# Shared weight pieces for the first four output tiles, more warm-up matmuls, and y stores by quarters

**Profiler page.** One profiled execution on the slowest core, in us unless ns is written; L12 is line 12 of the kernel. 1 busy time (PEld: TensorE's weight loads), 2 busy tenths in 40 slices (PEclk: granted clock), 3 DMA queues, 4 the chain that ended last, 5 costly groups with the idle time before them and its releaser, 6 DMA issues.

```text
span 364.9 us, 3962 instructions; the slowest of 8 cores (357.6 to 364.9 us)
## 1 busy us (share of the span) xinstructions
PE 350.3 (96%) x1501; PEld 286.8 (79%) x1501; DVE 228.3 (63%) x328; ACT 127.9 (35%) x174; POOL 55.4 (15%) x60
## 2 busy tenths in 40 slices
PE   5899999999999999999999999999999797999995
PEld 4777888888888888888888888888888566888884
DVE  2385535547245162451489999976687859976564
ACT  3373422333223132221243445454341315444410
POOL 5243222111121111211032005000000011010000
PEclk9699999999999999999999999999999898999999
DMA  7975931322323323233352886553419994331005
GB/s 190 258 245 161 264 115 61 114 83 93 115 65 110 96 77 117 65 108 111 97 190 68 238 217 126 114 168 118 143 40 162 262 285 144 116 117 57 0 31 202
DMA packets 13780, 48.72 MB, mean 134 GB/s; under 512 B 1696, under 2 KB 1824, under 8 KB 13632
## 3 DMA queue, kind: packets, MB, share of 16 engines
q1 hardware_dynamic: 8928, 30.50, 30.4%
q0 software_dynamic: 4832, 17.96, 16.3%
HBM read 44.26 MB, written 4.19 MB: 133 GB/s over the span
## 4 chain that ended last, share of the span: by engine, by line
PE 81%; DMA 13%; DVE 3%; issue 1%; SPq 0%; ACT 0%; POOL 0%; DVEq 0%; POOLq 0%; ACTq 0%
PE bank L656 43%; PE bank L748 12%; PE bank L749 12%; PE bank L750 12%; DMA w_raw<-w1T 6%; DMA x_raw<-xT 6%; PE bank L667 2%; DMA w_start<-w0T,index 2%; PE bank L676 1%; DVE c L559 1%; DVE w_lo L543 1%; DVE s L537 0%; DVE w_raw L525 0%; DVE w_lo L485 0%; DVE w_raw L526 0%
## 5 line engine op out<-in xcount | busy, mean ns | idle before, releaser
L656 PE MATMUL bank<-x_hi,w_hi 128*128 128x512 f32 x256 | 101.3, 396 | 3.8 <-ACT w_hi L404 3.2
L656 PE MATMUL bank<-x_lo,w_hi 128*128 128x512 f32 x256 | 100.7, 393 | 0.0
L656 PE MATMUL bank<-x_hi,w_lo 128*128 128x512 f32 x256 | 98.5, 393 | 0.0
L748 PE MATMUL bank<-w_hi,x_hi 128*128 128x512 f32 x224 | 89.1, 398 | 4.9 <-DVE w_lo L543 4.9
L749 PE MATMUL bank<-w_hi,x_lo 128*128 128x512 f32 x224 | 88.3, 394 | 0.0
L750 PE MATMUL bank<-w_lo,x_hi 128*128 128x512 f32 x224 | 88.1, 393 | 0.0
L429 ACT ACTIVATE w_hi<-w_raw 128x512 fp32r<-128x512 f32 x96 | 57.2, 626 | 85.1 <-DVE w_raw L526 41.3
L543 DVE TENSOR_TENSOR w_lo<-w_raw,w_hi 128x512 fp32r<-128x512 f32 x96 | 63.6, 693 | 18.2 <-ACT w_hi L429 18.0
L485 DVE TENSOR_TENSOR w_lo<-w_raw,w_hi 128x1024 fp32r<-128x1024 f32 x28 | 34.3, 1224 | 46.0 <-ACT w_hi L404 46.0
L404 ACT ACTIVATE w_hi<-w_raw 128x1024 fp32r<-128x1024 f32 x28 | 29.7, 1059 | 90.2 <-PE bank L656 83.5
L656 PEld LDWEIGHTS bank<-x_hi,w_hi 128*128 128x128 f32 x256 | 48.9, 191 | 15.6 <-issue 3.6
(11 more groups left out here) (46 smaller groups left out, 181.1 us busy)
## 6 DMA issues: line engine op xcount, KB each, us to landing
w_raw<-w1T SPq DMA_DIRECT2D x16, 768.0 KB, 6.4
w_raw<-w1T SPq DMA_DIRECT2D x16, 512.0 KB, 4.4
y<-c SPq DMA_DIRECT2D x16, 256.0 KB, 3.8
x_raw<-xT SPq DMA_DIRECT2D x7, 512.0 KB, 6.5
bias<-bias SPq DMA_DIRECT2D x4, 256.0 KB, 8.9
x_last<-xT SPq DMA_DIRECT2D x1, 512.0 KB, 5.3
w_raw<-w0T,index POOLq DMA_INDIRECT x28, 4.5
w_start<-w0T,index POOLq DMA_INDIRECT x6, 6.0
```

The source lines that it names most:

```text
L656: mm = pe.matmul(bank[:], w0_split[g % SLOTS0][w_part][:, k % KP], x_part(x_low, k), start=(k == 0 and not w_part and not x_low), stop=(k ...
L748: pe.matmul(bank[:], x_hi, w_hi[:], start=new, stop=False, skip_group_check=goes_on)
```

**Starting point.**

- median of 3 runs: 365.35 us (364.82 to 365.62)
- the profiled execution's own time: 366.68 us
- span of its slowest core (core 3): 364.9 us
- spans of cores 0 to 7: 363.3, 360.9, 357.6, 364.9, 359.9, 358.0, 359.8, 363.0 us
- mean granted TensorE clock of cores 0 to 7: 0.990, 0.993, 0.994, 0.981, 0.993, 0.990, 0.994, 0.984
- core 3, busy: PE 350.3 us (96%, 1501 matmuls), VectorE 228.3 (63%), ScalarE 127.9 (35%), GpSimd 55.4 (15%)
- core 3, DMA: 48.72 MB, 134 GB/s over the span

**Reference program.**

```python
def _L0_cond_ref(x, weight, adapter_ids):        # weight (8, 2048, 2048)
    return jnp.einsum('bsi,boi->bso', x, weight[adapter_ids])

def _L1_cond_ref(x, adapter_mapping, W, b, lora_As, lora_Bs):   # rank 16, SCALING 2
    base_out = jnp.einsum('bti,oi->bto', x, W) + b
    lora_h = jnp.einsum('bti,bir->btr', x, lora_As[adapter_mapping])
    return base_out + jnp.einsum('btr,bro->bto', lora_h, lora_Bs[adapter_mapping]) * SCALING

x = x + _L0_cond_ref(x, L0_cond_weight, itok_B_3_7)             # x (8, 512, 2048) float32
x = x + _L1_cond_ref(x, itok_B_0_23, L1_cond_W, L1_cond_b, L1_cond_lora_As, L1_cond_lora_Bs)
```

**Modification.** In stage 0 the first four output tiles now share weight pieces: one piece holds two steps over k for four tiles instead of eight steps for one, and the host lays these weights out so. The first such piece is gathered by two halves, one step over k each, and x comes in 9 chunks, the first two of one step, the others of two. A chunk of x is issued when the one two before it has landed, and the gathers of the pieces follow the landing of the x chunks. In the last shared piece the tiles are finished one after the other, each with a signal. The warm-up is 22 matmuls instead of 13. In stage 1 the quarters of block 0 are stored after chunks 5 and 7 of the first phase of block 1 (C22, C11) and 1 and 3 of the second (C12, C21), with a semaphore for each quarter.

```diff
--- before.py
+++ after.py
@@ -74,31 +74,57 @@
     BANKS0 = 4
     RAW1, RING, RING_EARLY = 4, 8, 6
     SUMMED_EARLY = 3
+    STORES_AT = {(0, 5): [C22], (0, 7): [C11], (1, 1): [C12], (1, 3): [C21]}
     EARLY, LATE = 5, 2
-    WARM = 13
+    WARM = 22
     H_AT = 6
+    FIRST_TILES = 4
     ADD_AHEAD = RING - 1
     W0_SPLIT_ORDER = [(GP - 3) % SLOTS0, (GP - 2) % SLOTS0, (GP - 1) % SLOTS0]
-    groups = [range(2)] + [range(t, t + 1) for t in range(2, NT - BANKS0)] + [range(NT - BANKS0, NT)]
-    pieces = [(t, part) for group in groups for part in range(PIECES) for t in group]
-    steps = [(g, h * KP // 2, (h + 1) * KP // 2) for h in range(2) for g in range(2)]
-    steps += [(g, 0, KP) for g in range(2, GP)]
+    shared = KT // 2
+    groups = [range(t, t + 1) for t in range(FIRST_TILES, NT - BANKS0)] + [range(NT - BANKS0, NT)]
+    pieces = [(None, j) for j in range(shared)] + [(t, part) for group in groups for part in range(PIECES)
+                                                    for t in group]
+    steps = [(0, 0, KP // 2), (0, KP // 2, KP)] + [(g, 0, KP) for g in range(1, GP)]
+    x_chunks = [(0, 1), (1, 2)] + [(k, k + KX) for k in range(KX, KT, KX)]
+    def table_piece(g):
+        t, part = pieces[g]
+        return part if t is None else shared + (t - FIRST_TILES) * PIECES + part
     def steps_until(g, k=KP - 1):
         return 1 + next(i for i, (piece, first, last) in enumerate(steps) if piece == g and first <= k < last)
+    def x_until(k):
+        return 1 + next(i for i, (first, last) in enumerate(x_chunks) if first <= k < last)
+    def tile_pieces(t):
+        return shared if t < FIRST_TILES else pieces.index((t, PIECES - 1)) + 1
+    def tiles_summed_at(g):
+        if g in (shared - 1, shared):
+            return range((g - shared + 1) * 2, (g - shared + 2) * 2)
+        t, part = pieces[g]
+        return range(t, t + 1) if t is not None and part == PIECES - 1 else range(0)
     def pair_done(g):
-        t, part = pieces[g]
-        return t // 2 if part == PIECES - 1 and t % 2 else None
-    def tile_pieces(t):
-        return pieces.index((t, PIECES - 1)) + 1
+        return next((t // 2 for t in tiles_summed_at(g) if t % 2), None)
+    def a_pair_at(g):
+        early = {shared - 3: 0, shared - 1: 1, shared + 3: 2}
+        return early.get(g, g // 4 if g % 4 == 1 and g // 4 > 2 else None)
     chunks = [(block, phase, q) for block in range(BLOCKS) for phase in range(2) for q in range(PAIRS)]
...
@@ -304,11 +332,11 @@
         @block_of_engines.sync
         def _(sp):
             sp.dma_start(rows_sb[:], rows).then_inc(rows_loaded, 16)
-            for i in range(XC):
+            for i, (first, last) in enumerate(x_chunks):
                 if i >= 2:
-                    sp.wait_ge(x_loaded[i - (1 if i == 2 else 2 if i < XC // 2 else 3)], 16)
-                sp.dma_start(x_chunk(i), xT[i]).then_inc(x_loaded[i], 16)
+                    sp.wait_ge(x_loaded[i - 2], 16)
+                sp.dma_start(x_chunk(i), xT[first // KX][:, first % KX:first % KX + last - first]
+                             ).then_inc(x_loaded[i], 16)
             sp.dma_start(eye_sb[:], eye).then_inc(eye_loaded, 16)
             for n, (block, phase, q) in enumerate(chunks):
                 if n == 0:
@@ -330,11 +358,13 @@
                 else:
                     sp.dma_start(w1_raw[n % RAW1][:, A12_2:A22_2 + 1], w1T[block, q, :, W_A12:W_A22 + 1]
                                  ).then_inc(w1_loaded[n % RAW1], 16)
-                if block > 0 and phase == 0 and 2 <= q < 2 + 2 * TT:
-                    for quarter, tt in stored_quarters(block - 1)[2 * (q - 2):2 * (q - 1)]:
-                        sp.wait_ge(c_added, c_done(block - 1, quarter, tt))
-                        sp.dma_start(c_rows(block - 1, quarter, tt), c[:, quarter, tt]).then_inc(c_stored, 16)
+                if block > 0 and (phase, q) in STORES_AT:
+                    for quarter in STORES_AT[phase, q]:
+                        for tt in range(TT):
+                            sp.wait_ge(c_added, c_done(block - 1, quarter, tt))
+                            sp.dma_start(c_rows(block - 1, quarter, tt), c[:, quarter, tt]
+                                         ).then_inc(c_stored[quarter], 16)
                 if phase == 0 and q == PAIRS - 1:
                     if block == 0:
                         sp.wait_ge(h_done, PAIRS)
...
@@ -364,23 +394,25 @@
                     cols = w1_raw[n % RAW1][:, place, col:col + P]
                     pool.tensor_tensor(cols, cols, eye_sb[:, 0:P], ALU.add).then_inc(eye_added, 1)
-            pool.wait_ge(index_ready, 4)
+            pool.wait_ge(index_ready, 1)
             halves = w0T.rearrange("r (h n) -> (r h) n", h=2)
             for i, (g, first_k, last_k) in enumerate(steps):
-                t, part = pieces[g]
-                if i < 4:
+                if i < 2:
                     gather(w0_start[g][:, first_k:last_k].rearrange("p k o -> p (k o)"), halves, GP + i, w0_first[i])
                     continue
-                if g == 3:
-                    pool.wait_ge(x_loaded[XC - 3], 16)
+                if g == 1:
+                    pool.wait_ge(index_ready, 4)
+                if 2 <= g < len(x_chunks) - 1:
+                    pool.wait_ge(x_loaded[g], 16)
                 if g >= 4 + RAW0:
                     pool.wait_ge(w0_ready, steps_until(g - RAW0))
-                gather(w0_raw_of(g)[:].rearrange("p k o -> p (k o)"), w0T, t * PIECES + part,
+                gather(w0_raw_of(g)[:].rearrange("p k o -> p (k o)"), w0T, table_piece(g),
                        w0_first[i] if g < 4 else w0_loaded[g % RAW0])
                 if g == 4:
-                    gather(a_raw[:].rearrange("p k r -> p (k r)"), lora_a, GP + 4, a_loaded)
+                    gather(a_raw[:].rearrange("p k r -> p (k r)"), lora_a, GP + 2, a_loaded)
                 if g == 6:
-                    gather(b_raw[:], lora_b, GP + 5, b_loaded)
+                    gather(b_raw[:], lora_b, GP + 3, b_loaded)
             for n in range(RAW1):
                 add_eye(n)
             for n, (block, phase, q) in enumerate(chunks):
...
@@ -436,20 +468,16 @@
                 act.wait_ge(h_done, PAIRS)
                 act.activation(h_raw[:, 0:2 * HT], h_even[:], ACT.Copy).then_inc(h_copied, 1)
-            x_hi_chunk(0)
-            x_hi_chunk(1)
-            for i in range(2):
-                w0_hi(i)
-            for i in range(2, 5):
+            for i in range(4):
                 x_hi_chunk(i)
                 w0_hi(i)
-            for i in range(5, XC):
-                x_hi_chunk(i)
-            for g, (t, part) in enumerate(pieces):
+            for g in range(GP):
+                if g + 4 < len(x_chunks):
+                    x_hi_chunk(g + 4)
                 if g + SLOTS0 < GP:
                     w0_hi(steps_until(g + SLOTS0) - 1)
-                if g % 4 == 1:
-                    a_hi(g // 4)
+                if a_pair_at(g) is not None:
+                    a_hi(a_pair_at(g))
                 if g == 10:
                     b_hi()
                 if g in (GP - 3, GP - 2):
...
@@ -493,7 +521,10 @@
             def sum_x1(t):
-                dve.wait_ge(w0_used, tile_pieces(t))
+                if t < FIRST_TILES - 1:
+                    dve.wait_ge(first_tile_done, t + 1)
+                else:
+                    dve.wait_ge(w0_used, tile_pieces(t))
                 if t >= 2:
                     dve.wait_ge(x1_ready, t // 2)
                 places = stage[:, B21:B22 + 1] if t % 2 else stage[:, B11:B12 + 1:B12 - B11]
@@ -554,7 +585,7 @@
                         before = bias_sb[quarter // 2][:]
                         dve.wait_ge(bias_loaded, (block + 1) * 2 * 16)
                         if block > 0:
-                            dve.wait_ge(c_stored, block * 4 * TT * 16)
+                            dve.wait_ge(c_stored[quarter], block * TT * 16)
                     bank = banks[BANKS_OF[block][GOES_ON.get(product, product)] + tt]
                     dve.tensor_tensor(c[:, quarter, tt], bank[:], before, ALU.add).then_inc(c_added, 1)
...
@@ -695,27 +721,38 @@
             mm.then_inc(zeros_used, 1)
-            for first_k in range(0, KP, KX):
-                pe.wait_ge(x_ready, first_k // KX + 1)
-                for g in range(2):
-                    pe.wait_ge(w0_hi_done, steps_until(g, first_k))
-                    for k in range(first_k, first_k + KX):
-                        w0_products(g, k, ((0, 0), (0, 1)))
-                for g in range(2):
-                    pe.wait_ge(w0_ready, steps_until(g, first_k))
-                    for k in range(first_k, first_k + KX):
-                        mm = w0_products(g, k, ((1, 0),))
-                    if first_k == KP - KX:
-                        mm.then_inc(w0_used, 1)
-            for g in range(2, GP):
+            for k in range(2):
+                pe.wait_ge(x_hi_done, x_until(k))
```

(81 more changed lines are left out.)

**Forecast.** The prediction took the slowest core to be bound by TensorE's wait for data at the start and by stores delaying weight loads in block 1: 365.35 - 4.6 - 6.5 = 354.2 us; predicted 354.0 us, range 351.0 to 359.0.

**Effect.** Change in run time: -1.6%.

| | before | after |
|---|---|---|
| median | 365.09 us (364.22 to 365.62, 4 runs) | 359.37 us (357.93 to 359.80, 4 runs) |
| ratio | | 0.984, 95% interval 0.980 to 0.987 |
| span of the slowest core of the profiled execution | 364.9 us (core 3) | 358.0 us (core 5) |
| spans of all cores | 357.6 to 364.9 us, mean 360.9 | 354.0 to 358.0 us, mean 355.8 |

The change makes the kernel 1.6% faster, about half of what was forecast, and the time lies just above the range. The experiments ran on two other chips, each with the kernel before beside them, so ratios are compared, or kernels of one chip.

What follows compares the result with a forecast made beforehand.

Steps and rivals of the forecast that it cites:

- 4.6 us at the start: Start of stage 0: shared pieces give first data at about 8 us; effective start moves from 13.8 to 9.2 us.
- 6.5 us at the beginning of block 1: Stage 1, block 1: with y stores moved, weight loads go ahead; 6.5 of 7.2 us lost counted as saved.
- the 9.2 forecast: Stage 0: 22 warm-up matmuls end at about 9.1 us; real work follows almost without gap, at full clock.
- strongest other side: Eight pieces each 0.8 us late at the start, stores still delaying loads: ends at 366.5 us; slower given 0.04.
- the undisturbed cores: Cores at 357.6 us before gain only the start saving and meet at about 353 us.

**Why the prediction was half wrong.**

The forecast was 354.0 us (351.0 to 359.0), from 365.35 less 4.6 us at the start and less 6.5 us at the beginning of block 1; the time is 359.37 us. The direction and one of the two mechanisms were right; the start was not. That the time came so near the range is partly luck: as the sum below shows, one miss hid part of the other.

**The main cause of the gain is the place of the y stores.** With that part alone the kernel took 363.16 us where the kernel before took 369.75 on the same chip, ratio 0.983 (0.977 to 0.988); the whole change has 0.984 (0.980 to 0.987). Before, the queue of SyncE waited for finished sums and issued no weight load from 257.90 to 272.93 us; the loads that followed stood among 2 MB of stores, and on the slowest core TensorE waited 4.9 us and lost more at half clock (the granted clock was 0.81 in two stretches of 9 us). After, there is no such wait on the slowest core, and stage 1 lasts 156.2 to 158.3 us on all cores instead of 158.3 to 165.1. Over the mean of the cores stage 1 makes 4.3 of the 5.1 us by which the span fell. Whether the wait in the queue or the stores' share of the transfers cost more was not separated.

**This term was sized too small, for the slowest core.** It was put at 6.5 us, from 7.2 us read in two windows of 9 us of core 3, with no figure for the difference. The 9 us between those windows stood in no term:

```profile
292.00:301.00 9.00, 8.21 (x35) 6.13 (x34) 4.78 (x8) 1.67 (x3) 1.39 (x4) 1.00 0.95 284
```

They hold 35 matmuls, worth 8 us at 0.23 us each, so about 1 us more was lost there. Between the slowest cores of the two profiled executions stage 1 became 8.8 us shorter (165.1 to 156.3), and 4.3 us over the mean of the cores.

**The term that failed is the start, 4.6 us.** It assumed that the weight pieces keep ahead of TensorE once the real work begins. Of this the first half came true: the real matmuls began at 9.76 us, at the full clock, close to the 9.2 forecast. But the start does not hang on its first piece, and the pieces did not keep ahead. All eight cores then waited 0.9 to 3.7 us for piece 1, and the slowest core 2.6 us more for piece 2, after which the granted clock was half for some 2.7 us. Stage 1 began 1.7 us sooner on the mean core, and between the slowest cores 1.2 us later (195.1 to 196.3 us). On another chip the new start alone made the kernel 3.4 us faster, by the interval 1.5 to 5.9, so it is worth something, but not what was put down for it on the chip of the forecast. The arithmetic behind the term was not the fault: on a core where two x chunks were held back and no piece came late, stage 1 began at 190.1 us, 5.0 us ahead of the 195.1 us of the slowest core before, though on another chip. The forecast's strongest other side had each of eight pieces 0.8 us late and the stores delaying the loads as before; late pieces came true, one or two on each core, and delaying stores did not.

The sum, between the slowest cores of the two profiled executions: +1.2 us at the start, -8.8 us in stage 1, +0.7 us behind it: -6.9 us, where -11.1 was forecast. The start is 5.8 us worse than its term, the stores 2.3 us better.

**Why the pieces come late.** On the slowest core piece 2, 0.5 MB, was issued at 13.48 us, since its gather waits for a chunk of x to land, and took 9.36 us to land while the core moved 257 to 302 GB/s in all. For piece 1 the runs show the cause: x chunks that are needed later shared the way. With two of these chunks held back until the piece ahead of them had landed, the split of piece 1 into its high and low parts began at 13.8 instead of 15.0 us on average (on another chip at 13.3, where with the new start alone it was 15.0), though fewer bytes moved in all on each core from 10 to 15 us, and the wait before it fell from 2.2 to 0.9 us. The Trainium skill, "DMA: Bandwidth & Descriptors", section "Queues, rings and completion order", states that each DMA engine takes turns between the queues it has work for, a packet at a time. The traces agree as far as they show it: on the slowest core piece 1, issued at 5.70 us on GpSimd's queue, landed at 14.47, no sooner than the x chunk that SyncE's queue issued at 5.67 (13.22), and over the mean of the cores it landed 1.4 us sooner once later chunks were held. Holding x back is no full cure: waits of 1.2 us per core then stood before pieces 2 and 3, and the time was 361.25 us against 361.85 on the same chip, within the intervals. Piece 2 hangs on its issue too: with each gather issued one x chunk sooner, 5.2 us for piece 2, its split began 1.3 us sooner on average (17.5 against 18.9 us), while the wait before piece 1 did not grow (2.2 against 2.4 us). How much of the 2.64 us wait for piece 2 on the slowest core is late issue and how much the shared way stays open.

**The longer warm-up earns nothing that shows.** With 13 warm-up matmuls instead of 22 the kernel took 360.15 us, in one execution, against a median of 361.85 for the changed kernel on that chip. On cores 4 to 7 stage 1 began at 193.6 us on average, with 22 at 193.5. On one of them the first of its 24 matmuls ahead of piece 1 ran at half clock; they ended at 18.88 us, and piece 1 was there without a wait. The half clock was paid out of time in which TensorE would have waited anyway.

**The cores do not meet at one value.** The forecast had the undisturbed cores gain the start alone and meet the others at about 353 us. The spread in stage 1 went away, but the start now spreads the cores, from 191.3 to 196.3 us for the begin of stage 1. The metric takes the slowest of eight, so in that execution what the start gives the mean core, 1.7 us, is lost in it. That is no rule: on another chip the start alone gave 3.2 us on the mean core and 3.4 us in the time.

What stays open: with the start alone the ratio was 0.990 (0.984 to 0.996), and with the stores alone 0.983, on one chip; the two would multiply to 0.973, but the whole change gave 0.984 and 0.982 on two other chips. Whether it would have given 0.973 on that one was not measured; with its gathers issued one x chunk sooner it gave 0.976 there (0.971 to 0.982).

**What to carry to other kernels.**

Where a queue carries both loads and stores, look for the point at which it waits for a result: a store that stands in the queue before its sum exists holds up every load behind it, here for 15 us. Moving the stores a few loads later was worth 6.6 of 369.75 us here. At a start that waits for data, follow the third and fourth transfer, not only the first: an earlier first matmul, or a warmer clock, loses its worth in the wait for a next piece that still lands late. With eight cores and the slowest one as the metric, size a saving on every core, since the core that loses most before need not be the one that is slowest after: here it was core 3 before and core 5 after.

**What the runs showed of the hardware.**

A gather of 0.5 MB took 9.36 us beside x chunks on another queue, and a weight piece landed sooner (13.33 against 14.83 us) when fewer bytes moved in all (134 against 198 GB/s on that core from 10 to 15 us). In the changed kernel a wait of TensorE of 2.64 us was followed at once by matmuls at half speed, 0.43 us apart, and so was one of 2.13 us on another core. A wait of 1.60 us was followed by matmuls 0.22 to 0.31 us apart. One of 3.73 us was too at first (0.31 and 0.37 us), and they fell to 0.43 us behind that. So the length of a wait alone did not tell how the clock came out of it.
